# Degree products, ones column, ScalarE copies and grouped ranks in the projection stage of a GNN, attention and expert kernel

## The diff under test

K's lower part and the copy of the transposed rows go from VectorE to ScalarE. The degree products of a tile are issued one tile later. The valid column becomes a 129th column of V in each half; only in the last chunk it is copied from the valid mask. The ranking is cut in six groups of blocks, each with its own PSUM region; when the comparisons of a group are done, its ranks are finished and its rows scattered, while VectorE goes on.

```diff
 # shared: V gets a 129th column per half, set to 1.0 once; six PSUM regions for the counts
-        v_t = sb(nc, ctx, "p_v", [TT, TILES, D])
+        v_t = sb(nc, ctx, "p_v", [TT, TILES, H2, KROW])
+        GROUPS = ((0, 12), (12, 22), (22, 31), (31, 38), (38, 44), (44, NT))
+        less_ps = [deg_ps[:, 0:NT], stat_ps[:, 0:NT], k_ps[:, 0:NT], v_ps[:, 0:NT], tab_ps[:, 0, 0:NT], tab_ps[:, 1, 0:NT]]
+        group_of = [n for n, (lo_b, hi_b) in enumerate(GROUPS) for b in range(lo_b, hi_b)]
 # GpSimd
+            nc.gpsimd.memset(v_t[:, :, :, P:], 1.0).then_inc(consts, 1)
-            pool.wait_ge(ranki_ok, START + 1)
-            for i in range(NT):
-                nc.gpsimd.indirect_dma_start(
+            for n, (b0, b1) in enumerate(GROUPS):
+                pool.wait_ge(ranki_ok, START + n + 1)
+                for i in range(b0, b1):
+                    nc.gpsimd.indirect_dma_start(
...
 # TensorE, in chunk()
-                    add_up(g, j)
+                    if j:
+                        add_up(g, j - 1)
...
+                if final:
+                    pe.wait_ge(valid_ok, START + H2)
                 for b in range(H2):
                     for j in range(TILES):
-                        nc.tensor.matmul(kv_ps[:, b * KROW:b * KROW + P], k_t[:, j, b * P:(b + 1) * P],
-                                         v_t[:, j, b * P:(b + 1) * P], start=(j == 0), stop=(j == TILES - 1))
-                    for j in range(TILES):
-                        last = nc.tensor.matmul(kv_ps[:, b * KROW + P:(b + 1) * KROW], k_t[:, j, b * P:(b + 1) * P],
-                                                valid[:, bass.ds(g * TILES + j, 1)], start=(j == 0), stop=(j == TILES - 1))
+                        last = nc.tensor.matmul(kv_ps[:, b * KROW:(b + 1) * KROW], k_t[:, j, b * P:(b + 1) * P],
+                                                v_t[:, j, b, :], start=(j == 0), stop=(j == TILES - 1))
                 last.then_inc(kv_mm, 1)
+                add_up(g, TILES - 1)
 # TensorE, counts of the comparisons
             for i in range(BLOCKS):
                 pe.wait_ge(hits_ok, START + i + 1)
                 for b in range(i + 1, NT):
-                    last = nc.tensor.matmul(deg_ps[:, b:b + 1], hits[i % 3][:, (b - i - 1) * P:(b - i) * P], ones_h[:],
+                    last = nc.tensor.matmul(less_ps[group_of[b]][:, b:b + 1], hits[i % 3][:, (b - i - 1) * P:(b - i) * P], ones_h[:],
                                             start=False, stop=False, skip_group_check=True)
                 last.then_inc(hits_used, 1)
+                if group_of[i + 1] != group_of[min(i + 2, BLOCKS)] or i + 1 == BLOCKS:
+                    nc.tensor.matmul(less_ps[group_of[i + 1]], zero[:], zero[:, 0:NT], start=False, stop=True,
+                                     skip_group_check=True).then_inc(hits_mm, 1)
 # ScalarE, in chunk()
+                act.wait_ge(rows_out, START + 16 * g)
...
+                    act.wait_ge(k_mm, START + 4 * g + j + 1)
+                    nc.scalar.activation(kneg[:, j, :], k_ps[0:TT, 0:D], ACT.Relu, scale=-1.0).then_inc(kneg_ok, 1)
-                    nc.scalar.activation(kexp[:, j, :], kneg[:, j, :], ACT.Exp).then_inc(kexp_ok, 1)
+                    nc.scalar.activation(kexp[:, j, :], kneg[:, j, :], ACT.Exp, scale=-1.0).then_inc(kexp_ok, 1)
...
+                    act.wait_ge(rows_mm, START + 4 * g + j + 1)
+                    nc.scalar.activation(rows[:, j, :], rows_ps[0:TT, 0:D], ACT.Copy).then_inc(rows_ok, 1)
 # VectorE, in chunk()
-                dve.wait_ge(rows_out, START + 16 * g)
...
-                    nc.vector.tensor_scalar(kneg[:, j, :], k_ps[0:TT, 0:D], 0.0, None, ALU.min).then_inc(kneg_ok, 1)
...
-                    nc.vector.tensor_copy(rows[:, j, :], rows_ps[0:TT, 0:D]).then_inc(rows_ok, 1)
 # VectorE, ranking: compare(i) is the body of the old loop over i, compare_own(i) of the old loop over own tiles
+            def rank(n):
+                b0, b1 = GROUPS[n]
+                rows_end = min(b1, BLOCKS)
+                mine = slice(b0, b1)
+                for i in range(b0, b1):
+                    compare_own(i)
...
+                nc.vector.tensor_tensor(rank_f[:, mine], rank_f[:, mine], less_ps[n][:, mine], ALU.subtract).then_inc(rankf_ok, 1)
+                dve.wait_ge(rankf_ok, START + done + 3)
+                nc.vector.tensor_copy(rank_i[:, mine], rank_f[:, mine]).then_inc(ranki_ok, 1)
+                nc.vector.sem_inc(rankf_ok, 1)
+
+            due = {min(b1 + 1, BLOCKS - 1): n for n, (b0, b1) in enumerate(GROUPS) if b1 < NT}
+            for i in range(BLOCKS):
+                compare(i)
+                if i in due:
+                    rank(due[i])
+            rank(len(GROUPS) - 1)
```

More of the change, by code:

```diff
@@ L151, in stage_project @@
         tab_ok = sems(nc, ctx, "p", "tab_ok0 tab_ok1")
-        k_mm, v_mm, v_ok = sems(nc, ctx, "p", "k_mm v_mm v_ok")
+        k_mm, v_mm, v_ok, valid_ok = sems(nc, ctx, "p", "k_mm v_mm v_ok valid_ok")
         (src_in, noise_in, xrows_in, hist_set, before_ok, part_ok, digits_ok, deg_ok, vcol_ok, vrow_mm, vrow_ok, vrow_out,
@@ L196, in _ @@
             pool.wait_ge(xrows_in, START + 16)
-            pool.wait_ge(ranki_ok, START + 1)
-            for i in range(NT):
-                nc.gpsimd.indirect_dma_start(
-                    out=t["xs"], out_offset=bass.IndirectOffsetOnAxis(ap=rank_i[:, i:i + 1], axis=0),
-                    in_=xrows[:, i, :], in_offset=None).then_inc(moved, 16)
+            for n, (b0, b1) in enumerate(GROUPS):
+                pool.wait_ge(ranki_ok, START + n + 1)
+                for i in range(b0, b1):
+                    nc.gpsimd.indirect_dma_start(
+                        out=t["xs"], out_offset=bass.IndirectOffsetOnAxis(ap=rank_i[:, i:i + 1], axis=0),
+                        in_=xrows[:, i, :], in_offset=None).then_inc(moved, 16)
         @block.sync
@@ L300, in chunk @@
                 pe.wait_ge(kv_ok, START + g)
+                if final:
+                    pe.wait_ge(valid_ok, START + H2)
                 for b in range(H2):
                     for j in range(TILES):
-                        nc.tensor.matmul(kv_ps[:, b * KROW:b * KROW + P], k_t[:, j, b * P:(b + 1) * P],
-                                         v_t[:, j, b * P:(b + 1) * P], start=(j == 0), stop=(j == TILES - 1))
-                    for j in range(TILES):
-                        last = nc.tensor.matmul(kv_ps[:, b * KROW + P:(b + 1) * KROW], k_t[:, j, b * P:(b + 1) * P],
-                                                valid[:, bass.ds(g * TILES + j, 1)], start=(j == 0), stop=(j == TILES - 1))
+                        last = nc.tensor.matmul(kv_ps[:, b * KROW:(b + 1) * KROW], k_t[:, j, b * P:(b + 1) * P],
+                                                v_t[:, j, b, :], start=(j == 0), stop=(j == TILES - 1))
                 last.then_inc(kv_mm, 1)
-            pe.wait_ge(consts, START + 3)
+                add_up(g, TILES - 1)
+            pe.wait_ge(consts, START + 4)
             mean(0, 0)
@@ L329, in _ @@
             nc.tensor.transpose(rows_ps[0:NT, 0:P], v_col[:], ident[:]).then_inc(vrow_mm, 1)
-            nc.tensor.matmul(deg_ps[:, 0:NT], zero[:], zero[:, 0:NT], start=True, stop=False, skip_group_check=True)
+            pe.wait_ge(std_ok, START + NCH)
+            pe.wait_ge(k_ok, START + 4 * NCH)
+            pe.wait_ge(v_ok, START + 4 * NCH)
+            for c in range(2):
+                pe.wait_ge(tab_ok[c], START + 2 * NCH)
+            for bank in less_ps:
+                nc.tensor.matmul(bank, zero[:], zero[:, 0:NT], start=True, stop=False, skip_group_check=True)
             for i in range(BLOCKS):
@@ L334, in _ @@
                 for b in range(i + 1, NT):
-                    last = nc.tensor.matmul(deg_ps[:, b:b + 1], hits[i % 3][:, (b - i - 1) * P:(b - i) * P], ones_h[:],
+                    last = nc.tensor.matmul(less_ps[group_of[b]][:, b:b + 1], hits[i % 3][:, (b - i - 1) * P:(b - i) * P], ones_h[:],
                                             start=False, stop=False, skip_group_check=True)
                 last.then_inc(hits_used, 1)
-            nc.tensor.matmul(deg_ps[:, 0:NT], zero[:], zero[:, 0:NT], start=False, stop=True,
-                             skip_group_check=True).then_inc(hits_mm, 1)
-            pe.wait_ge(rankf_ok, START + 4)
+                if group_of[i + 1] != group_of[min(i + 2, BLOCKS)] or i + 1 == BLOCKS:
+                    nc.tensor.matmul(less_ps[group_of[i + 1]], zero[:], zero[:, 0:NT], start=False, stop=True,
+                                     skip_group_check=True).then_inc(hits_mm, 1)
+            pe.wait_ge(rankf_ok, START + 4 * len(GROUPS) + 1)
             pe.wait_ge(vrow_ok, START + 1)
@@ L363, in chunk @@
                 act.wait_ge(tab_out, START + 16 * g)
+                act.wait_ge(rows_out, START + 16 * g)
+                if final:
+                    act.wait_ge(w_in, START + 16 * 7)
+                    act.wait_ge(consts, START + 4)
```

(38 more changed lines are left out.)

## What the kernel has to compute

```python
def _forward(x, edge_index, deg_noise, gat_w, ...):        # in the GNN
    proj = (x @ gat_w.T).reshape(n, NH, FOUT)              # the table: projection and scores
    s_src = jnp.sum(proj * gat_a_src, -1)
    s_tgt = jnp.sum(proj * gat_a_tgt, -1)
    ...
    deg = jax.ops.segment_sum(jnp.ones((src.shape[0],), x.dtype), src, num_segments=n)
    perm = jnp.argsort(deg + deg_noise, stable=True)
    inv = jnp.argsort(perm)
    y = _mamba(x[perm], ...)
    h_attn = _layer_norm(x + y[inv], ln_global_g, ln_global_b)
```

## Baseline

| | |
|---|---|
| time, median of 3 runs | 4398.98 us (4398.97 to 4408.35) |
| profiled execution | 4402.53 us, span 4400.1 us |
| sum of the last chunk's K^T V begins on VectorE | 444.33 us into the span |
| first comparison of the ranking | 458.47 us |
| first scatter | 593.01 us |
| TensorE granted clock, 120 to 200 us / 200 to 360 us / 480 to 520 us | 0.88 / 0.82 / 0.50 |

### Its profile

How to read it: one execution, slowest core, us unless ns; L and a number is a source line. 1 busy time by engine, 2 the same in 40 slices (tenths; PEclk the granted TensorE clock), 3 DMA queues, 4 the chain that set the end, 5 groups by cost and what they waited for, 6 DMA issues and landing times. The chain is left out here.

```text
span 4400.1 us, 77111 instructions
## 1 busy us (share of the span) xinstructions
PE 3398.0 (77%) x17592; PEld 2285.8 (52%) x17593; DVE 2918.2 (66%) x5843; ACT 2058.8 (47%) x4324; POOL 1826.4 (42%) x2018
## 2 busy tenths in 40 slices
PE   7887303777887888777873588888888289999998
PEld 5666202555555555555542355555555156666666
DVE  5666833999999999999985576666666233333333
ACT  3332614788878877777872122232322023333333
POOL 0000044777776767677772243443433112222222
PEclk8888555999999999999997789898989589999999
DMA  2221213444444544444576112121220432222221
GB/s 66 63 67 55 90 59 87 119 123 122 121 126 121 124 118 122 118 121 121 126 112 154 45 38 63 38 67 48 53 59 26 157 107 32 33 33 34 34 32 28
DMA packets 383506, 358.70 MB, mean 82 GB/s; under 512 B 169267, under 2 KB 342965, under 8 KB 382948
## 3 DMA queue, kind: packets, MB, share of 16 engines
q1 hardware_dynamic: 297524, 178.07, 16.1%
q0 software_dynamic: 68944, 161.55, 15.5%
q10 hardware_dynamic: 16704, 15.45, 1.3%
HBM read 281.34 MB, written 73.61 MB: 81 GB/s over the span
## 5 line engine op out<-in xcount | busy, mean ns | idle before, releaser
L746 POOL DMA_INDIRECT g_got<-t_table,g_idx x896 | 1007.4, 1124 | 266.9 <-issue 246.5
L890 PE MATMUL g_acc_ps<-g_got,g_sel 128*128 128x260 f32 x1792 | 476.1, 412 | 181.8 <-DVE g_got L1335 135.3
L1278 DVE TENSOR_TENSOR_SCAN m_h<-m_decay,m_state,m_drive 128x448 f32<-128x448 f32 x448 | 502.7, 1163 | 10.4 <-issue 3.5
L890 PEld LDWEIGHTS g_acc_ps<-g_got,g_sel 128*128 128x128 f32 x1792 | 355.7, 203 | 295.1 <-issue 224.6
L2361 PE MATMUL e_h_ps<-e_w,e_xT 128*128 x848 | 401.8, 597 | 29.8 <-SPq L2311 29.8
L2384 PE MATMUL e_y_ps<-e_w,e_hT 128*128 x1696 | 383.8, 379 | 0.8 <-DVE e_y L2502 0.8
L829 PE MATMUL m_y_ps<-m_hc,m_ident 128*128 128x448 f32 x896 | 381.7, 548 | 1.0 <-DVE m_hc L1286 1.0
L2384 PEld LDWEIGHTS e_y_ps<-e_w,e_hT 128*128 128x128 f32 x1696 | 314.0, 190 | 39.7 <-issue 1.4
L199 POOL DMA_INDIRECT t_xs<-r_xrows,r_rank_i x49 | 47.7, 974 | 604.4 <-DVE r_rank_i L489 589.8
L1025 ACT ACTIVATE m_decay<-m_dt,m_a_neg 128x448 f32<-128x448 f32 x448 | 273.3, 659 | 48.2 <-DMA g_target<-in_targets 16.2
L2331 POOL COPY e_at<-e_who 128x1 int32 (+1 forms) x106 | 19.2, 181 | 666.4 <-ACT e_wy L2434 661.8
(11 more groups left out here) (419 smaller groups left out, 7201.8 us busy)
## 6 DMA issues: line engine op xcount, KB each, us to landing
g_target<-in_targets SPq DMA_DIRECT2D x448, 128.0 KB
e_w<-in_ffn_W SPq DMA_DIRECT2D x16, 1024.0 KB, 10.8
g_got<-t_table,g_idx POOLq DMA_INDIRECT x896
e_rows<-t_xd ACTq DMA_DIRECT2D x106, 130.0 KB, 2.1
g_idx<-in_edges SPq DMA_DIRECT2D x448, 2.0 KB
t_table<-p_tab SPq DMA_DIRECT2D x14, 462.0 KB, 4.5
p_x<-in_xT SPq DMA_DIRECT2D x14, 448.0 KB, 5.2
t_xnT<-p_xn SPq DMA_DIRECT2D x14, 448.0 KB, 2.7
```

Source lines behind the costliest of these rows:

```text
L746: nc.gpsimd.indirect_dma_start(out=got[:, q, m, :], out_offset=None, in_=t["table"], in_offset=bass.IndirectOffsetOnAxis(ap=idx[:, q, m, 0 ...
L890: last = nc.tensor.matmul(acc_ps[:, b, 0:D + HEADS], sel[:, s % 2, b * PAIR + m, :], got[:, q, b * PAIR + m, 0:D + HEADS], start=(m == 0), ...
L1278: nc.vector.tensor_tensor_scan(h_t[:, k, :], decay[s % 2][:, k, :], drive[:, k, :], state[:, k, s:s + 1], ALU.mult, ALU.add).then_inc(scan ...
```

## Measured

The edit saved 3.4% of the run time.

The kernel takes 4251.31 us (median of 4 runs, 4235.49 to 4255.73) against 4398.98 before; the ratio is 0.9655, 95% interval 0.9632 to 0.9679. That is 147.7 us less by the medians. The profiled execution's span is 4252.1 us against 4400.1.

A forecast was written before the change was run, and what follows sets the result against it. The prediction took the kernel to be bounded here by two chains in a row in the first stage. From 4399 us it took 81 for the chunks and 43 for the ranking, giving 4275 us, range 4250 to 4312.

The forecast's parts named there:

- The loop over the engines: First stage, each tile: issuing degree products one tile later ends mutual waits of TensorE and VectorE; TensorE then sets the pace.
- the chunk term: First stage, 14 chunks: 5.8 us less per chunk, taken from 6.4 us, 81 us in all.
- a longer queue on ScalarE: First stage, each chunk: ScalarE's added operations reduce the expected 6.4 us gain to 5.8 us.
- a chunk's slow start: Chunk's beginning: first four K products take 2.03 us, the next tile's 1.10; this loss was expected to stay.
- The tail of a chunk: From last table product to next chunk's K product: about 3 us less, with the normalised input ready 5.4 us behind.
- The ranking: Ranking's scatters: issued in groups, 44 of 49 during the comparisons, ending near 611 us instead of 656; 43 us less.
- case for a slower kernel: ScalarE reloads tables for each Relu and Exp, 143 us in all, and scatters stall; about 4430 us, chance of slower 0.03.

## Looking back

### Why the prediction was right in direction and too small

The forecast was 4275 us, 124 us less; measured were 147.7 us less. The median, 4251.31 us, lies at the fast end of the forecast's range of 4250 to 4312; by the ratio of the runs, 0.9655 of 4398.98 us, it would be 4247.2 and just beyond it. Of the gain, 105.9 us came from the chunks and 46.8 from the ranking; the stages behind took 4.6 us more, and why is open. Point by point:

*The loop over the engines.* The prediction said that TensorE and VectorE wait for each other in every tile, TensorE for the one-hot vectors that VectorE compares and VectorE for the next tile's K product, because the degree products stand ahead of that product, and that issuing them one tile later opens the loop. That held. Made alone, with every operation left where it was, the later issue let the last chunk's K^T V sum begin at 328.83 us instead of 444.33, more than the whole change did (338.43). That TensorE no longer waits for the one-hot is the main cause of the measured outcome. The order is not the only way there: with the order left as before, moving K's lower part and the row copy to ScalarE and widening V by the 129th column gave 360.95. There the loop went from 5.58 to 4.94 us per tile, which is 1.9 us for the three times that it runs in a chunk, and a chunk became 6.2 us shorter; the rest came with the granted clock, 0.99 instead of 0.84, and with a shorter end of the chunk. On top of the order the move to ScalarE brought 0.7 us, and the 129th column took 10.3 us back (with that column in, the move was worth 14.9 us: without it the sum began at 353.29, in one run). The parts relieve the same wait and do not add up.

*The size of the chunk term: the step that failed.* The prediction took 5.8 us per chunk, 81 us in all: 3.4 us ahead of the last tile's table product, 3 behind it, less 0.6 for a longer queue on ScalarE, and nothing for a chunk's slow start (2.03 us for the first K products, 1.10 for the next tile's), which it kept. 105.9 were measured, 25 more, and three terms were mis-sized. The 0.6 us per chunk were not lost (14 x 0.6 = 8.4 us). The slow start did not stay in every chunk: in the second to the thirteenth, the time from the first K product to the product of the next mean was 4.5 to 5.6 us, 5.0 in the mean; in the changed kernel it is 4.5 to 5.7 in eight of them and 2.92 in four, 4.4 in the mean, which makes 7.3 us in all. And the last chunk was counted like the others: from its first K product to its sum it takes 17.70 us instead of 30.28, 12.6 less, as no next input has to be waited for there and the sum begins 2.3 us behind its last table product instead of 9.3. That is 6.2 us more than 3.4 and 3 give. Some 3 us are left for the waits in the tiles.

Much of what the waits cost came by way of TensorE's granted clock, 0.84 before and 0.92 after from 60 to 330 us. Products of zeros in TensorE's waits let the last sum begin 38.9 us earlier in the kernel before (clock 0.95), with every operation kept and the loop still 5.58 us per tile, and 19.4 us earlier in the changed one (clock 0.99). With zeros in both, the sums lie 86.4 us apart (405.41 and 318.98). So some 20 of the 105.9 us came with the clock: an estimate from these two runs, as the first stayed at 0.95.

*The tail of a chunk.* The prediction expected 3 us less between the last table product and the next chunk's K product, because the products with the valid column go and TensorE is then held only by the normalised input. The 3 us came (8.5 us in the mean, now 5.6), but for another reason, so that this number was luck: with the order alone the column's products stay and it is 5.5 us. Before, TensorE's wait of 2.11 us for the one-hot and K^T V products at the lower clock (2.05 us instead of 1.14) filled that time; with products of zeros in TensorE's waits and nothing else changed it was 6.1 us in the chunks whose clock held. (The chunk that the prediction read has 8.4 us, not 8.6: its next K product starts at 265.08 us.) The normalised input sets the time, as was foreseen, and with the order alone TensorE's work ended 1.18 us ahead of it. The 129th column therefore bought a longer wait, 2.97 us, and behind it the clock was low in most of the chunks: with the column's own products back the last sum began 10.3 us earlier, and with products of zeros in that wait 19.4 us earlier. The Trainium skill, "TensorE: Matmul & The Clock Gate", section "HAM oscillation — how this bites in real kernels", describes waits for transfers between groups of products, after which each next group starts at the lower clock. This case's trace agrees in part: behind the wait for the normalised input the V products took 1.6 to 1.9 us in nine chunks, but 1.03 in four.

*The ranking.* Foreseen were 43 us, with the third group of ranks due 116 us behind the first comparison, 27 scatters left from there, and their end near 611 us instead of 656 (45 us by these two times). Measured were 46.8 us: the third group came at 466.9, 114 us behind the first comparison, and the last scatter ended at 502.8 us, 608.6 on the clock of before (105.8 later). That step was right to 4 us. With the order alone, and so with the old ranking in one pass, the time from the first comparison to the next stage was 202.1 us as before; with the grouped ranks it was 155.3. Scatters did stall beside the comparisons, as the prediction's case for a slower kernel had it (up to 4.10 us instead of 0.97), but mostly in the groups that have time to spare.

*The case for a slower kernel.* It had ScalarE load a table for each Relu and Exp, 143 us in all. Between a chunk's first and last tile the trace after has no table load; two remain per chunk, both at its end.

### What to carry to other kernels

Where one engine's queue holds work that depends on a slow producer, move that work behind the next piece that the producer needs: here the order alone gave the whole gain of the chunks. Before taking work off TensorE, look at what it waits for at that place; if the wait only grows, the granted clock can take back more than the work cost. And parts that each shorten the same wait should be timed one at a time, as their gains do not add.

### What the runs showed of the hardware

- Products of zeros shortened the stage: 64 per chunk, 1.76 us of added work in a wait of 2.97 us, let the last chunk's sum begin at 318.98 instead of 338.43 us. The granted clock did not go by the length of single waits: with 1.48 us per tile and 1.72 us once per chunk it was 0.99, with 1.18 us once per chunk 0.97, with 2.97 us once per chunk 0.92, and with up to 2.11 us per tile 0.84.
- A scatter issued by GpSimd while VectorE compares f32 into bf16 without a row sum took as long as those comparisons lasted (4.10 us, ending 0.13 us behind them); beside comparisons with a row sum it took 0.97. The Trainium skill, "SBUF — State Buffer", section "SBUF: two separate sides", says that a DMA from GpSimd's queue cannot write its descriptors while VectorE runs an operation in a two-port mode. The trace agrees in that the comparisons without a row sum, at 0.57 ns per element (2.48 us for 4352) against 1.08 with one (6.61 us for 6144), are the ones that stall the scatter; no run here takes that stall by itself.
